# Scores of even and odd tokens in shared columns, and a softmax over one bank a round

**Profiler page.** One profiled execution on the slowest core, in us unless ns is written; L12 is line 12 of the kernel. 1 busy time (PEld: TensorE's weight loads), 2 busy tenths in 40 slices (PEclk: granted clock), 3 DMA queues, 4 the chain that ended last, 5 costly groups with the idle time before them and its releaser, 6 DMA issues.

```text
span 165.2 us, 7104 instructions; the slowest of 8 cores (161.7 to 165.2 us)
## 1 busy us (share of the span) xinstructions
PE 149.7 (91%) x3106; PEld 123.5 (75%) x3106; DVE 111.5 (67%) x211; ACT 103.9 (63%) x173; POOL 90.4 (55%) x117
## 2 busy tenths in 40 slices
PE   7999799899999999599996799896799968999992
PEld 5888599888588787388784687684677747788992
DVE  1000037996577999989497499996999997274631
ACT  3111738903896874969779959996659999144000
POOL 8249101920006569898598856998028580996000
PEclk9999999968999999999999999999999995999998
DMA  3799930065653931459257383383572730445524
GB/s 103 203 306 292 350 115 4 4 168 157 92 224 84 222 84 33 102 132 227 50 143 194 97 244 87 83 216 91 117 269 56 195 143 4 128 114 198 199 92 162
DMA packets 13502, 23.90 MB, mean 145 GB/s; under 512 B 3088, under 2 KB 4336, under 8 KB 13472
## 3 DMA queue, kind: packets, MB, share of 16 engines
q1 hardware_dynamic: 11472, 20.11, 42.3%
q0 software_dynamic: 1760, 3.18, 7.4%
q10 hardware_dynamic: 240, 0.16, 0.4%
HBM read 7.72 MB, written 4.19 MB: 72 GB/s over the span
## 4 chain that ended last, share of the span: by engine, by line
PE 34%; DVE 16%; issue 12%; ACT 6%; DMA 5%; SPq 4%; POOL 4%; DVEq 0%; POOLq 0%; ACTq 0%
PE ps_p L429 19%; PE ps_a L429 7%; DMA kd<-kt 4%; PE ps_s L445 4%; DVE weights L853 3%; DVE split L765 3%; DVE mx L820 3%; DVE ex L827 3%; SPq L203 2%; ACT kt L585 2%; PE ps_a L479 2%; POOL weights L969 2%; POOL kt L1000 2%; ACT pt L650 2%; SPq L207 2%
## 5 line engine op out<-in xcount | busy, mean ns | idle before, releaser
L429 PE MATMUL ps_p<-split,wk 128*128 128x512 f32 x144 | 37.6, 414 | 0.0
L429 PE MATMUL ps_p<-split,wo 128*128 128x512 f32 (+1 forms) x168 | 36.6, 372 | 0.7 <-DVE xs L879 0.7
L429 PEld LDWEIGHTS ps_p<-split,wo 128*128 128x128 f32 x168 | 28.5, 192 | 6.9 <-DVE xs L879 1.2
L429 PEld LDWEIGHTS ps_p<-split,wk 128*128 128x128 f32 x144 | 27.5, 197 | 7.1 <-ACT ks L610 0.8
L969 POOL TENSOR_TENSOR weights<-ex,inv 128x512 f32<-128x512 f32 x16 | 17.0, 1061 | 14.8 <-issue 12.0
L650 ACT ACTIVATE pt<-weights 32x512 f32<-32x512 f32 x32 | 20.1, 629 | 1.0 <-DVE weights L853 0.6
L199 POOL DMA_DIRECT2D kt_in<-ks x16 | 8.0, 510 | 17.3 <-ACT ks L610 16.7
L546 ACT ACTIVATE split<-oc,style 128x512 fp32r<-128x512 f32 (+1 forms) x20 | 11.1, 628 | 9.6 <-DMA oc<-ot 8.2
L639 ACT ACTIVATE ex<-ex 128x512 f32<-128x512 f32 x16 | 9.9, 628 | 11.7 <-DVE ex L827 11.7
L445 PEld LDWEIGHTS ps_s<-kd,kt 64*32 64x32 f32 x1024 | 10.7, 105 | 8.6 <-DMA kd<-kt 6.3
L445 PE MATMUL ps_s<-kd,kt 64*32 64x64 f32 x1024 | 12.3, 225 | 5.1 <-DMA kd<-kt 4.2
(11 more groups left out here) (88 smaller groups left out, 249.7 us busy)
## 6 DMA issues: line engine op xcount, KB each, us to landing
kd<-kt SPq DMA_DIRECT2D x32, 128.0 KB, 3.3
out<-xs SPq DMA_DIRECT2D x16, 256.0 KB, 3.0
xs<-in_x SPq DMA_DIRECT2D x3, 1024.0 KB, 7.0
oc<-ot SPq DMA_DIRECT2D x30, 64.0 KB, 2.5
oc<-ot POOLq DMA_DIRECT2D x18, 64.0 KB, 2.9
ks<-in_k_w_t SPq DMA_DIRECT2D x4, 256.0 KB, 7.1
xs<-in_x SPq DMA_DIRECT2D x4, 256.0 KB, 7.7
oc<-in_o_w_t SPq DMA_DIRECT2D x1, 1024.0 KB, 15.0
```

The costliest lines, as they stand in the source:

```text
L429: last = nc.tensor.matmul(bank, w[:, a, i, P * c:P * c + P], moving, start=(i == 0 and a == d), stop=(i == C - 1 and a == 1))
```

**Old kernel.**

| what | value |
|---|---|
| time, median of 3 runs | 171.14 us (169.81 to 173.21) |
| span of the profiled execution, slowest core | 165.2 us (cores: 161.7 to 165.2) |
| TensorE matmuls, busy | 149.7 us, 91% of the span |
| TensorE weight loads, busy | 123.5 us, 75% |
| VectorE, busy | 111.5 us, 67%, 211 instructions |
| ScalarE, busy | 103.9 us, 63%, 173 instructions |
| GpSimd, busy | 90.4 us, 55%, 117 instructions |
| DMA | 23.90 MB, mean 145 GB/s |
| granted TensorE clock, mean | 0.977 of full speed |

**Computes.**

```python
def modulated_linear(x, s, aff_w, aff_b, w, b):
    style = s @ aff_w.T + aff_b
    w_mod = w[None, :, :] * style[:, None, :]
    demod = jax.lax.rsqrt(jnp.sum(w_mod * w_mod, axis=2) + EPS)
    w_mod = w_mod * demod[:, :, None]
    return jnp.einsum('bni,boi->bno', x, w_mod) + b
# x: (32, 512, 512), s: (32, 256), H = 16 heads, D = 32
kx = modulated_linear(x, s, k_aff_w, k_aff_b, k_w, k_b).reshape(B, N, H, D)
q = k = v = kx
scores = jnp.einsum('bnhd,bnjd->bnhj', q, k) / math.sqrt(D)   # heads against heads, for each token
A = jax.nn.softmax(scores, axis=-1)
out = jnp.einsum('bnhj,bnjd->bnhd', A, v).reshape(B, N, F)
out = modulated_linear(out, s, o_aff_w, o_aff_b, o_w, o_b)
return x + out
```

**Modification.** The score matmuls of a round write one bank instead of two. A score matmul now takes all four groups (128 rows). For the even tokens the weights are 16 columns of keys and 16 of zeros, for the odd ones 16 of zeros and 16 of keys, and the two matmuls are added up in the same columns. ScalarE copies the keys of a round into `kz`, where the zeros lie between each even and odd token. Maxima, shift, exponentials, sums, inverses and mask run once a round over 512 columns. Normalising reads each block twice, with the mask, and still writes 512 columns twice a round; transposes and spreading keep their sizes. The attention matmuls wait for their `pt` half by half. `aff_o`, `rows_o` and `to_group` now lie inside `weights`. `OCT` is 4, `G` 4, `H` 16, `QT` 32.

```diff
         kt_in = sb("kt_in", [P, H, P])
         kt = sb("kt", [P, P, H])
         kd = sb("kd", [P, G, 2 * PAIRS, BLK])
+        kz = sb("kz", [P, 2 * PAIRS, 3, H])
         vs = sb("vs", [P, Q * OCT, P])
         ex = sb("ex", [P, 2, 512])
         mx = sb("mx", [P, 2, 32])
         inv = sb("inv", [P, 2, 32])
+        inv_pair = sb("inv_pair", [P, 2, 32, 2])
         weights = sb("weights", [P, 2, 2, 512])
-        pt = sb("pt", [P, 2, 2 * OCT * G // 2, P])
+        pt = sb("pt", [P, 2, OCT * G, P])
         ot = sb("ot", [P, 2, H, P])
         oc = sb("oc", [P, G, C, P])
-        aff_o = sb("aff_o", [P, SC, F])
-        rows_o = sb("rows_o", [P, F])
         prob, turned = weights[:, 0, :, :], weights[:, 1, :, :]
+        aff_o = weights[:, 0, :, :]
+        rows_o = weights[:, 1, 0, :]
+        to_group = weights[:, 1, 1, :].rearrange("p (h t) -> p h t", h=HC)
 
         wk_t = ks[:, :, :, :].rearrange("p g c t -> p g (c t)")
         wk_of = kt_in[:, :, :].rearrange("p h t -> p (h t)").rearrange("p (c f) -> p c f", c=C)
...
             def scores(r):
 
                 pe.wait_ge(s["kd_landed"], (r + 1) * G * DMA)
-                if r > 0:
-                    pe.wait_ge(s["shifted"], 2 * r)
+                pe.wait_ge(s["kz_ready"], r + 1)
+                if r >= 2:
+                    pe.wait_ge(s["shifted"], r - 1)
                 for q in (2 * r, 2 * r + 1):
                     for u in range(OCT):
-                        for pair in range(4):
-                            tok = QT * (q % Q) + 8 * u + 2 * pair
-                            column = 64 * (OCT * (q % 2) + u)
-                            for half in range(2):
-                                rows = slice(64 * half, 64 * half + 64)
+                        block = OCT * (q % 2) + u
+                        for t in range(2):
+                            for pair in range(4):
                                 last = nc.tensor.matmul(
-                                    ps_s[32 * pair:32 * pair + 32, half, column:column + 64],
-                                    kt[rows, tok:tok + 2, :].rearrange("p t h -> p (t h)"),
-                                    kd[rows, 2 * half:2 * half + 2, PAIRS * (q % 2) + 4 * u + pair, :],
-                                    start=True, stop=True)
+                                    ps_s[32 * pair:32 * pair + 32, r % 2, 64 * block:64 * block + 64],
+                                    kz[:, 4 * block + pair, t:t + 2, :].rearrange("p s h -> p (s h)"),
+                                    kd[:, :, 4 * block + pair, H * t:H * t + H],
+                                    start=(t == 0), stop=(t == 1))
                 last.then_inc(s["s_ps"], 1)
 
             def values(q):
@@ -463,14 +464,14 @@
             def attention(r):
 
                 pe.wait_ge(s["vs_ready"], 2 * r + 2)
-                pe.wait_ge(s["pt_act"], 2 * r + 2)
-                pe.wait_ge(s["pt_dve"], 2 * r + 2)
-                pe.wait_ge(s["pt_pool"], 2 * r + 2)
                 if r > 0:
                     pe.wait_ge(s["ot_ready"], 2 * r)
-                elif r == 0:
+                else:
                     pe.wait_ge(s["factors_o"], 3)
                 for q in (2 * r, 2 * r + 1):
+                    pe.wait_ge(s["pt_act"], q + 1)
+                    pe.wait_ge(s["pt_dve"], q + 1)
+                    pe.wait_ge(s["pt_pool"], q + 1)
                     for u in range(OCT):
                         n = OCT * (q % 2) + u
                         for g in range(G):
@@ -479,7 +480,7 @@
                                 last = nc.tensor.matmul(
                                     ps_a[32 * g:32 * g + 32, half, 64 * n:64 * n + 64],
                                     vs[rows, OCT * (q % Q) + u, 32 * g:32 * g + 32],
-                                    pt[rows, g // 2, 2 * n + g % 2, 64 * half:64 * half + 64],
+                                    pt[rows, q % 2, G * u + g, 64 * half:64 * half + 64],
                                     start=True, stop=True)
                 last.then_inc(s["av_ps"], 1)
 
...
                 act.wait_ge(s["parts_ps"], n)
                 nc.scalar.activation(rows, bank, ACT.Copy).then_inc(s["parts_out"], 1)
 
-            def exps(q):
-                act.wait_ge(s["shifted"], q + 1)
-                nc.scalar.activation(ex[:, q % 2, :], ex[:, q % 2, :], ACT.Exp, scale=SCALE).then_inc(s["exp_ready"], 1)
+            def spaced_keys(r):
+
+                if r < 2:
+                    act.wait_ge(s["kt_dve"], C)
+                else:
+                    act.wait_ge(s["kt_ready"], 2 * r - 2)
+                if r == 0:
+                    act.wait_ge(s["padded"], 4)
+                else:
+                    act.wait_ge(s["s_ps"], r)
+                k = 2 * r % Q
+                nc.scalar.activation(kz[:, :, 0:3:2, :],
+                                     kt[:, QT * k:QT * k + 2 * QT, :].rearrange("p (n t) h -> p n t h", t=2),
+                                     ACT.Copy).then_inc(s["kz_ready"], 1)
+
+            def exps(r):
+                act.wait_ge(s["shifted"], r + 1)
+                nc.scalar.activation(ex[:, r % 2, :], ex[:, r % 2, :], ACT.Exp, scale=SCALE).then_inc(s["exp_ready"], 1)
 
             def spread(q):
 
@@ -698,6 +714,7 @@
             act.wait_ge(s["wo_loaded"], DMA)
             act.wait_ge(s["factors_ko"], 4)
             project_out(C)
+            spaced_keys(0)
             for i in range(2):
                 split_x(2, i)
             project_out(C + 1)
@@ -717,10 +734,11 @@
                 if r == 0:
                     for i in range(2):
                         split_x(B - 1, i)
-                exps(q0)
-                exps(q1)
+                exps(r)
                 values_out(q0)
                 values_out(q1)
+                if r + 1 < ROUNDS:
+                    spaced_keys(r + 1)
                 if r == 0:
                     for i in range(2, C):
                         split_x(B - 1, i)
@@ -813,44 +831,43 @@
             def across(columns):
                 return columns.unsqueeze(2).to_broadcast([P, 32, H])
 
-            def maxima(q):
-
-                r = q % 2
-                dve.wait_ge(s["s_ps"], q // 2 + 1)
-                nc.vector.tensor_reduce(mx[:, r, :], by_token(ps_s[:, r, :]), AX_X, ALU.max).then_inc(s["max_ready"], 1)
-
-            def shift(q):
-                r = q % 2
-                if q >= 2:
-                    dve.wait_ge(s["prob_ready"], q - 1)
-                dve.wait_ge(s["max_ready"], q + 1)
-                nc.vector.tensor_tensor(by_token(ex[:, r, :]), by_token(ps_s[:, r, :]), across(mx[:, r, :]),
+            def maxima(r):
+
+                dve.wait_ge(s["s_ps"], r + 1)
+                nc.vector.tensor_reduce(mx[:, r % 2, :], by_token(ps_s[:, r % 2, :]), AX_X,
+                                        ALU.max).then_inc(s["max_ready"], 1)
+
+            def shift(r):
+
+                if r >= 2:
+                    dve.wait_ge(s["prob_ready"], 2 * r - 2)
+                dve.wait_ge(s["max_ready"], r + 1)
+                nc.vector.tensor_tensor(by_token(ex[:, r % 2, :]), by_token(ps_s[:, r % 2, :]), across(mx[:, r % 2, :]),
                                         ALU.subtract).then_inc(s["shifted"], 1)
 
-            def sums(q):
-                r = q % 2
-                dve.wait_ge(s["exp_ready"], q + 1)
-                nc.vector.tensor_reduce(mx[:, r, :], by_token(ex[:, r, :]), AX_X, ALU.add).then_inc(s["sum_ready"], 1)
-
-            def inverses(q):
-                r = q % 2
-                dve.wait_ge(s["sum_ready"], q + 1)
-                nc.vector.reciprocal(inv[:, r, :], mx[:, r, :]).then_inc(s["inv_ready"], 1)
-
-            def mask_inverses(q):
-
-                pairs = inv[:, q % 2, :].rearrange("p (n t) -> p n t", t=2)
-                dve.wait_ge(s["inv_ready"], q + 1)
-                nc.vector.tensor_tensor(pairs, pairs, pair_mask.unsqueeze(1).to_broadcast([P, 16, 2]),
+            def sums(r):
+                dve.wait_ge(s["exp_ready"], r + 1)
+                nc.vector.tensor_reduce(mx[:, r % 2, :], by_token(ex[:, r % 2, :]), AX_X,
+                                        ALU.add).then_inc(s["sum_ready"], 1)
+
+            def inverses(r):
+                dve.wait_ge(s["sum_ready"], r + 1)
+                nc.vector.reciprocal(inv[:, r % 2, :], mx[:, r % 2, :]).then_inc(s["inv_ready"], 1)
+
+            def mask_inverses(r):
+
+                dve.wait_ge(s["inv_ready"], r + 1)
+                nc.vector.tensor_tensor(inv_pair[:, r % 2, :, :],
+                                        inv[:, r % 2, :].unsqueeze(2).to_broadcast([P, 32, 2]),
+                                        pair_mask.unsqueeze(1).to_broadcast([P, 32, 2]),
                                         ALU.mult).then_inc(s["inv_masked"], 1)
 
             def turn(q):
-                r = q % 2
                 dve.wait_ge(s["prob_ready"], q + 1)
                 if q >= 2:
```

(65 more changed lines are left out.)

**Predicted.** The prediction took TensorE, busy 91% of the span, to bound the kernel. Its terms, +1.5 (score matmuls) - 1.9 (last attention's wait) - 0.7 (smaller waits) = -1.1 us, gave 170.0 us, range 166.5 to 173.5 us.

**After the run.** The edit cost 3.4% of the run time.

The changed kernel takes 175.43 us as a median of four runs (173.61 to 185.59), beside 170.47 us for the kernel before (168.51 to 173.21). The ratio is 1.034 with a 95% interval of 1.020 to 1.048; runs that a lower clock on part of the cores had disturbed are left out of every ratio here. The span of the slowest core is 171.8 us where it was 165.2.

A forecast was written before the change was run, and what follows sets the result against it.

The forecast's parts named there:

- the score matmuls on 128 rows: Score matmuls on TensorE's path: 12 to 14.5 ns a record, adding 0 to 2.5 us, estimate 1.5 us.
- a wait at the last attention: TensorE's 1.91 us wait for the last spread before the last attention: removed by a softmax chain over 2 us shorter.
- small waits: Smaller waits of TensorE for VectorE: give back perhaps 0.7 us.
- Most of this is off TensorE's path: Softmax in eight rounds: VectorE loses 16 us, ScalarE loses 5 and gains a 9 us copy, mostly without delaying TensorE.
- The feared doubling to 24.6 us: Strongest way to slower: score matmuls lose all overlap of the array's halves, 12.3 us become 24.6, kernel 181 us.
- ScalarE's copy: Added copy of 1024 columns a round on ScalarE: some 1.1 us each, 9 us in all.
- The wait of 1.45 us for the fifth round's keys: TensorE's wait for the diagonal keys: a DMA's wait of 1.45 us, which stays.

**Why the prediction was wrong.**

The forecast was 170.0 us and no change; the kernel took 175.43 us against 170.47 us, ratio 1.034, and 1.055 in a second timing. The sum was +1.5 us for the score matmuls on 128 rows, -1.9 us for a wait at the last attention and -0.7 us for small waits.

**What decided it was not in the sum.** The main cause is the new place of four VectorE subtractions (they make the low halves of the split operand of a projection; ScalarE makes the high halves), which the diff moved from ahead of the sums of the softmax to behind the mask of its inverses. With these put back ahead of the sums, and all else of the change kept, the kernel took 166.08 us where the changed one took 176.04 and the kernel before 167.02 on the same chip: ratio 0.993 (0.988 to 0.998) in place of 1.055. Moved late in the kernel before, with nothing else changed, they made it 1.058 times as long. The step that failed is the sentence "Most of this is off TensorE's path", said of what the change does to VectorE and ScalarE, with no term in the sum for the move. It can hold for the softmax passes, but VectorE takes its program in order (in the trace the sum, the inverses, the mask, then the subtractions), and the subtractions that moved behind them are on the path: TensorE's first projection of outputs waits for them, 4.05 us in place of none.

**Where the time goes.** In the fifth round, 11.7 us in place of 5.7 pass between the attention and the next scores; two rounds later it is 7.3 in place of 5.7. The two places make 7.6 us, beside 6.6 us by which the span of the slowest core grew. The low halves stand behind a sum that waits 4.16 us for ScalarE's exponential, and ScalarE gets to it only after four spreads and four high halves. TensorE stands for 4.05 us. Its granted clock then falls from 1.00 to 0.50, so the first projections run partly at 1.2 GHz. With the subtractions set between sums and inverses, where GpSimd no longer disturbs them (2.73 us for four), these 24 matmuls still took 7.37 us behind a wait of 3.53 us, against 5.86 us where the wait was only 0.72 us and the clock stayed at 1.00: 1.5 us for the clock. The third part is GpSimd's normalising, which ran beside the late subtractions and made four of them 4.34 us in place of 2.74. Two rounds later, at full clock, the projections needed 7.3 us in the changed kernel and 5.86 us with the collision removed, 1.4 us.

The subtraction has two inputs in SBUF. The Trainium skill, "SBUF — State Buffer", section "Who interferes with whom", says that a VectorE instruction with two SBUF inputs contends with a GpSimd instruction that reads SBUF, and calls the port pair that the two share an exclusive lock. The trace agrees in direction: both slowed down, VectorE's four subtractions to 4.34 us from 2.74 and GpSimd's two normalisings to 2.91 us from 2.08. No run took one of the two inputs away, so none shows that the ports are the reason.

**The price of the score matmuls was too low.** The forecast took 1.5 us, 2.5 at the most, from matmuls of the same tile with twice the columns at 29 ns a record. They went from 12.3 to 16.2 us, 15.8 ns a record: half the columns cost more than half the time. Widening them alone in the kernel before cost 0.8% (0.3 to 1.3%), 1.3 us, since waits for the keys' DMA took in much of the rest (the idle time before the scores fell from 5.1 to 2.9 us). So the busy time was mis-sized and what reached the end was close to the 1.5 us forecast. The feared doubling to 24.6 us did not come. The Trainium skill, "TensorEngine Tiling (Array Packing)", lists under its available configurations eight tiles at 64x32 and four at 128x32. The tiles halve; the trace shows 1.3 times the busy time, not twice.

**The gain was there, by other terms.** The forecast took back the wait of 1.91 us at the last attention whole. It fell to two of about 0.3 us, but TensorE then waits 0.77 us for the low halves ahead of the projections, so 0.5 us of idle time went. The rest of the gain came from the clock: in the kernel before it fell behind the wait, to 0.81 as the mean of the 9 us from 136 us on, and the next 24 matmuls took 6.69 us in place of 5.83. That was so on five of the eight cores; on the other three they took 5.82 to 5.83 us behind much the same wait. On the slowest core, from the end of the projections before the last attention to the end of those 24 matmuls it is 10.3 us before and 8.8 us after, 1.5 us of gain where 1.9 was forecast. The two waits of 0.52 and 0.23 us for VectorE ahead of projections of outputs are gone, the 0.7 us of the forecast, and ScalarE's copy took 1.055 us where 1.1 was forecast. The wait of 1.45 us for the fifth round's keys, which the forecast said stays, is gone too. With the order mended the change is worth 0.7%, about 1.2 us, beside the 1.1 us that the sum gave for the change without the move. That closeness is in part luck: in that kernel the score matmuls cost 3.7 us more and not 1.5, and the idle time before them gave back 2.9 us (5.1 to 2.2) that the sum did not have.

The slowest core of the changed kernel also shows 1.6 us more from the last attention to the end than the kernel before (30.0 against 28.4 us), where the last low halves ran beside GpSimd's bias addition (4.27 us for four in place of 2.47). The second trace of the same kernel has 28.4 us there, so this is left out of the cause.

What stays open is why the same kernel cost 3.4% in one timing and 5.5% in the other. More of the difference lies with the kernel before (medians of 170.47 and 167.02 us) than with the changed one (175.43 and 176.04 us). The second trace of the changed kernel shows 0.50 clock for longer after the stall (8.45 in place of 7.75 us for the 24 matmuls) and 0.74 to 0.83 again two rounds later, but what sets the length was not tried.

**What to carry to other kernels.**

When a diff shortens one chain on an in-order engine, list what else moved in that engine's program, and ask of each instruction who waits for it; an instruction for another consumer belongs ahead of the first wait that its data don't need. A wait that opens on TensorE is to be priced with the clock that it may lose (3.53 us of wait and 1.5 us in slower matmuls, in the run that showed the clock's part alone); a wait that closes may give that back too (here 0.9 us). VectorE instructions with two SBUF inputs are best placed where GpSimd is idle or issuing DMAs (here 2.74 us for four, against 4.34 us beside its multiplications).

**What the runs showed of the hardware.**

Behind idle times of 3.27 us and more on TensorE, before the fifth round's projections, the 24 matmuls of 128x512 that followed took 7.3 to 8.8 us on every core of four traces, in place of 5.8 to 5.9 (the upper values hold the collision too), and the granted clock of the slowest core was 0.50 for 3 us and more. Behind 0.7 us they took 5.82 to 5.86 us.

A shorter wait sometimes costs the clock and sometimes not. Ahead of the last attention of the kernel before, the eight cores wait 1.71 to 1.95 us. On five of them the next 24 matmuls took 6.63 to 7.32 us (the clock of the slowest was 0.50 from 138 to 140 us), and on three 5.82 to 5.83 us. With the scores widened the waits are 1.63 to 1.94 us, and one core alone lost the clock, behind 1.71 us, with 7.37 us for the 24 matmuls. And 1.89 us ahead of the third scores of the kernel before, and 2.20 us there in the changed kernel with the low halves put back, left the clock at 1.00. So the length of the wait alone does not say whether the clock falls, and no run shows what decides.

Fp32 matmuls of 64 columns took 12.0 ns a record on 64x32 tiles and 15.8 ns on 128x32 ones, and 29 ns with 128 columns on the latter. Four subtractions of 128x512 with both inputs in SBUF took 2.74 us alone and 4.34 us beside GpSimd's multiplications, which themselves went from 2.08 to 2.91 us for two.
